# Routing of a token tile in the step of its norm: rows kept per tile, chosen set by compares, slots from max8 on a based count

## The chip, the cores and the metric

One core of a Trainium2 chip (trn2). The metric is the device time of one execution in microseconds, the median of the runs given.

## The reference

A gated linear attention layer over 2 x 512 tokens of 256 features (16 heads of 16, chunks of 64), then a mixture of experts. Cut to what the change touches:

```python
# attention part: o = GLA(x); y = o @ Wo (state S carried over 8 chunks of 64 per sequence)
x1 = layernorm(x + attn)                       # post-norm
scores = softmax(x1 @ gate_w.T)                # 64 experts
topk_w, topk_idx = top_k(scores, 6)
# place of a (token, choice) in its expert's buffer: how many earlier
# choices of the same expert; beyond CAP = 64 it is dropped
pos = arange(T * K) - offsets[sorted_e]
buf_tok[sorted_e, pos] = sorted_tok ; buf_w[sorted_e, pos] = sorted_w
hid = silu(g) * u                              # per expert, I = 96
routed[tok] += (hid @ down_proj) * w
out = layernorm(x1 + routed + shared(x1))      # shared expert, 192 wide
```

## The kernel before, in words

Tokens are taken in 8 tiles of 128 (NT = 8; tile m on 128 partitions). Five engines each run their own in-order queue; between them stand semaphores only. The attention part is a software pipeline that is written out by hand: `run_tiles` calls a `tile_step(i, par)` for each engine with i from -2 to 9, and in step i the engine works on tile i ("now"), prepares tile i+1 ("nxt"), and finishes tile i-1 ("prev") and tile i-2. The order of the calls in each `tile_step` is the order of that engine's queue.

On TensorE a step is: `state` (the chunk sums into PSUM bank PX), `values`, `out_proj` of tile i-1, `queries_keys` of i+1, `attend` and `attend_state` of i (into VO), `count` of tile i-2, `t_x1` of i-1 (transposes of the normed rows into bank X7), `low_rank`, `output_gate`, `scores` of i+1 (into SC), `decay_in`, `t_k`, `t_o` of i (into tA), `logits` of i-1.

The post-norm and routing of a tile m go through all engines:

- VectorE `post_sum` adds the residual with a sum accumulator, `post_mean` divides; ScalarE `ln_std` makes the squared deviations with an accumulator, then Ln and Exp; VectorE `post_norm` writes x1s.
- ScalarE copies x1s to x1_all (`keep_x1`), the transposed rows to x1T and on to x1T_all (`ev_x1`, `keep_x1T`), and, a step later, x1_all to one of two row buffers (`fill_rows`). A row buffer can be filled only when the scatter of the tile two before has landed (the wait on d_scat).
- TensorE makes logits; in the step after, VectorE takes the eight largest and their indices (`top8`, `top8_index`), compares an iota with six indices (`one_hot`, 384 wide), reduces to the chosen set (`selection`), and TensorE's `count` multiplies it with a strict triangle and adds the sum of earlier tiles (sel_acc), into PX[:, 0:64]. `place` and `place_end` pick each choice's position from PX by another 384-wide product and reduction, and form the slot numbers, with an offset of NOWHERE for those over capacity.
- GpSimd `dispatch` issues 6 indirect DMAs per tile, one per choice, which scatter the 128 rows (1096 bytes: x1, six weights, six indices, six destinations) to slot_rows in HBM.

The early shared experts (tiles 0 to 4; `shared_in`, `shared_step`) follow on TensorE, begun inside steps 7 and 8. SP waits for all scatters (`d_scat`), then loads slots of 128 rows for each of 32 pairs of experts (`pair_step`): transpose, gate and up, down, and an indirect scatter to choice_rows. Expert weights are loaded ahead by SP into a ring. Late shared experts and a closing sum and norm follow (`halves`, `stats`, `norm`: bn_stats and bn_aggr on VectorE).

A wait for PX before, in `state` of tile m:

```python
if alive(m - 3, NT):
    pe.wait_ge(s["pm"], m - 2)
```

Lines: every copy of ScalarE is L734, every matmul L447, transposes L455, L473, L555, L687, the indirect scatter of rows L416.

Of the kernel before, what the change touches and what calls it, by code (L numbers as in the profile page):

```python
# [14 lines left out]
P = 128  # L15
# [6 lines left out]
C = 64  # L22
# [8 lines left out]
ROW = HID + 3 * K  # L31
WCOL, ICOL, DCOL = HID, HID + K, HID + 2 * K
# [9 lines left out]
C_ID, C_BLK, C_TRI, C_ONE, C_CAUS, C_SCAN, C_EI, C_D, C_ECOL, C_PAR, C_EPS, C_END = np.cumsum(  # L42
    [0, P, P, P, P, C, KC * P, E, NT * K, NP, 2, 1]).tolist()


def constants():
# [53 lines left out]
def build(nc, consts, x, xT_in, Wq, Wk, Wv, Wg1, Wg2, Wgate, Wo, norm_w, gate_wT, sg_wT, su_wT, sd_wT, gup, down, out):  # L100
# [4 lines left out]
    with ExitStack() as ctx:  # L105
# [27 lines left out]
        eps_col = cst[:, C_EPS:C_EPS + 1]  # L133

# [45 lines left out]
        ysum = sb("ysum", [P, 1])  # L180
        nmean = sb("nmean", [P, 1])
        dev2 = sb("dev2", [P, HID])
        vsum = sb("vsum", [P, 1])
        v_ln = sb("v_ln", [P, 1])
        rstd = sb("rstd", [P, 1])
        x1s = [sb(f"x1s{b}", [P, HID]) for b in range(2)]
        x1T = sb("x1T", [P, KC, P])
        x1_all = sb("x1_all", [P, NT, HID])
        rows = [sb(f"rows{b}", [P, ROW]) for b in range(2)]
        idx_f = sb("idx_f", [P, K])  # L190
# [9 lines left out]
        oh = sb("oh", [P, K, E])  # L200
        sel = sb("sel", [P, E])
        sel_acc = sb("sel_acc", [P, E])
        pm = sb("pm", [P, K, E])
        pos = sb("pos", [P, K])
        over = sb("over", [P, K])
        slot_f = sb("slot_f", [P, K])
        slot_u = [sb(f"slot_u{b}", [P, K], U32) for b in range(2)]
# [14 lines left out]
        base = x1_all  # L222

        cin = [wgu_r[:, 2 * m:2 * m + 2, :, :].rearrange("p a b n -> p (a b n)") for m in range(NT)]
        half_sum = [x1T_all[:, b * K // 2:(b + 1) * K // 2, :].rearrange("p a n -> p (a n)") for b in range(2)]
# [20 lines left out]
        for n in ("ident cst xT0 xT w_low w_val w_gate w_qk w_out w_ffn nw xall fill zero pre prefilled wo_ready low1 "  # L246
                  "lowp low Vp V zp qk absd expd lnd gk Dc ex ab kh qh kbd khTp Kt sc am fc Pp T0 T1 U "
                  "og sq sigm qbd ms msl rs sgt on of oTp oT Wop y mv vs vl rst x1 x1Tp x1T x1c x1Tc lgp lg mx ix nmx es idx oh "
                  "sel wr cum acc pm pos sf slot xrow rec "
# [17 lines left out]
        def run_tiles(body):  # L267

            for i in range(-2, NT + 2):
                body(i, i % 2)  # L270
# [105 lines left out]
        def _(pool):  # L376
# [12 lines left out]
            pool.memset(sel_acc[:, :], 0.0).then_inc(s["pre"], 1)  # L389
# [30 lines left out]
            def tile_step(i, par):  # L420
# [4 lines left out]
                if alive(i - 2, NT):  # L425
                    dispatch(i - 2, par)
# [803 lines left out]
```

## Time and profile before

| | us |
|---|---|
| median of 3 runs | 243.41 (242.36 to 246.04) |
| the profiled execution | 242.73 |
| its span in the profile | 240.9 |
| TensorE busy (matmul) | 215.1 |
| VectorE busy | 148.9 |
| ScalarE busy | 130.6 |
| GpSimd busy | 92.5 |

The profile is of one execution, the times of others. Busy shares are means over stages with different limits, so the stages are read apart: the tile loop ends at about 109.65 us with its last full step, the expert pairs begin at 146.

### The profile page before, as it was taken

The page shows a single profiled execution, that of the slowest core. Times are in us where ns is not written, and L with a number is a line of the kernel's source. Part 1 is how long each engine was busy: PE and PEld are TensorE (multiplying, and loading weights), DVE is VectorE, ACT ScalarE, POOL GpSimd, SP SyncE. Part 2 cuts the span into 40 slices and gives each one's busy share as a digit, 9 for nine tenths or more (in the row PEclk, how much of TensorE's full clock was granted, in tenths as well). Part 3 has the DMA queues.
Part 4 walks back from the last instruction along what each step waited for, and adds up shares of the span by engine and source line. Part 5 has one row for each costly group of instructions (what it writes and reads, how often), then busy time and mean ns, then how long its engine had stood idle before and what let it go on. Part 6 is the DMA issues. An engine that isn't in the chain of part 4 may idle for free.

```text
span 240.9 us, 5239 instructions
## 1 busy us (share of the span) xinstructions
PE 215.1 (89%) x1616; PEld 162.3 (67%) x1616; DVE 148.9 (62%) x578; ACT 130.6 (54%) x395; POOL 92.5 (38%) x120
## 2 busy tenths in 40 slices
PE   3979999999999999989674997998979979897993
PEld 2857878787878887878563884554545546495772
DVE  0237584887879787989845334654555555425794
ACT  2476587787968697884536013555445444412221
POOL 9000006205446271726576750446344454520000
PEclk9999999999999999999976599999999999997999
DMA  5999999999995627211991007489999992239961
GB/s 167 364 353 247 244 182 261 371 417 420 332 300 162 232 95 222 92 46 62 278 302 35 10 1 186 114 244 324 331 321 309 345 332 87 90 107 423 420 251 65
DMA packets 26489, 55.08 MB, mean 229 GB/s; under 512 B 4069, under 2 KB 14043, under 8 KB 26338
## 3 DMA queue, kind: packets, MB, share of 16 engines
q1 hardware_dynamic: 21506, 39.80, 55.3%
q0 software_dynamic: 4960, 14.99, 16.8%
q8 instruction: 12, 0.20, 0.4%
q14 instruction: 11, 0.09, 0.1%
HBM read 34.25 MB, written 22.76 MB: 237 GB/s over the span
## 4 chain that ended last, share of the span: by engine, by line
PE 54%; DMA 19%; DVE 10%; POOL 6%; issue 5%; ACT 4%; SPq 1%; DVEq 0%; POOLq 0%; ACTq 0%
PE VO L447 13%; PE QK L447 10%; DMA choice_rows<-soft,dest 9%; PE tB L447 8%; PE SC L447 7%; POOL slot_rows L416 6%; PE PX L447 5%; DMA slot_rows<-rows,slot_u 4%; DMA wdn_r<-in_down 4%; PE tA L447 3%; DVE x1T_all L1189 3%; PE X L447 2%; DVE Sst L1200 2%; DVE bnf L1194 1%; DMA wg<-in_wg 1%
## 5 line engine op out<-in xcount | busy, mean ns | idle before, releaser
L416 POOL DMA_INDIRECT slot_rows<-rows,slot_u x48 | 48.0, 1000 | 43.1 <-ACT rows L734 27.1
L438 POOL DMA_INDIRECT choice_rows<-soft,dest x32 | 31.1, 972 | 39.2 <-DVE dest L1181 30.8
L447 PEld LDWEIGHTS QK<-xT,wgu_r 128*128 128x128 f32 x128 | 17.0, 209 | 0.8 <-issue 0.4
L447 PE MATMUL QK<-xT,wgu_r 128*128 128x128 f32 x128 | 17.5, 295 | 0.0
L447 PE MATMUL SC<-wgu_r,Kbd 128*128 128x256 f32 x64 | 15.3, 381 | 2.0 <-ACT wgu_r L734 1.4
L447 PE MATMUL QK<-wgu_r,Sst 128*64 128x192 f32 x128 | 13.9, 338 | 1.4 <-DMA wdn_r<-in_down 1.2
L447 PE MATMUL VO<-wdn_r,wgu_r 128*64 128x32 f32 x256 | 14.8, 224 | 0.0
L447 PEld LDWEIGHTS SC<-wgu_r,Kbd 128*128 128x128 f32 x64 | 12.0, 190 | 4.0 <-issue 2.5
L447 PEld LDWEIGHTS VO<-wdn_r,wgu_r 128*64 128x64 f32 x256 | 13.9, 138 | 1.2 <-issue 0.3
L447 PE MATMUL VO<-wgu_r,Sst 128*64 128x192 f32 x128 | 13.9, 338 | 0.5 <-ACT Sst L734 0.5
L966 DVE COPY_PREDICATED wgu_r<-cst,SC 128x1024 f32<-128x1024 int32 x8 | 10.4, 1304 | 6.4 <-PE SC L447 6.3
L734 ACT ACTIVATE wgu_r<-Qh 32x256 f32<-32x256 f32 x32 | 13.1, 411 | 1.7 <-DVE Qh L1029 1.4
L734 ACT ACTIVATE wdn_r<-VO 64x256 f32<-64x256 f32 x32 | 12.1, 378 | 2.0 <-PE VO L447 1.1
L447 PE MATMUL VO<-wgu_r,xT 128*64 128x256 f32 (+1 forms) x128 | 12.7, 337 | 0.0
L408 POOL TENSOR_TENSOR fc<-fa,fb 128x2 f32<-128x2 f32 x16 | 2.9, 206 | 24.4 <-ACT fb L801 24.4
L447 PE MATMUL PX<-wdn_r,Sst 96*64 96x256 f32 x64 | 10.0, 387 | 2.3 <-DVE Sst L1164 2.3
L1013 DVE SCALAR_TENSOR_TENSOR soft<-tB,soft 128x512 f32<-128x512 f32 x8 | 5.4, 680 | 10.4 <-ACT soft L779 10.4
L447 PEld LDWEIGHTS VO<-wgu_r,xT 128*64 128x64 f32 x128 | 8.9, 138 | 3.9 <-issue 2.5
L925 ACT ACTIVATE soft<-PX,wsel 128x256 f32<-128x256 f32 x16 | 7.6, 473 | 6.5 <-PE PX L447 6.5
L1175 DVE SCALAR_TENSOR_TENSOR junk<-late,cst 128x6 f32<-128x6 f32 x32 | 7.2, 224 | 6.2 <-DMA choice_rows<-soft,dest 5.2
L1168 DVE TENSOR_TENSOR Sst<-Sst,QK 128x96 f32<-128x96 f32 x16 | 4.1, 254 | 11.1 <-ACT Sst L919 11.1
L447 PE MATMUL X<-wdn_r,Sst 96*64 96x256 f32 x64 | 10.0, 389 | 1.0 <-DVE Sst L1164 0.9
(161 smaller groups left out, 531.7 us busy)
## 6 DMA issues: line engine op xcount, KB each, us to landing
wgu_r<-in_gup SPq DMA_DIRECT2D x32, 384.0 KB, 6.8
wdn_r<-in_down SPq DMA_DIRECT2D x32, 192.0 KB, 8.1
wgu_r<-choice_rows SPq DMA_DIRECT2D x8, 768.0 KB, 9.0
slot_rows<-filler SPq DMA_DIRECT2D x1, 4384.0 KB, 28.0
late<-slot_rows SPq DMA_DIRECT2D x32, 137.0 KB, 5.6
choice_rows<-zeros POOLq DMA_DIRECT2D x4, 768.0 KB, 12.1
choice_rows<-zeros POOLq DMA_DIRECT2D x2, 1536.0 KB, 13.1
late<-in_x SPq DMA_DIRECT2D x1, 1024.0 KB, 9.5
```

The costliest lines, as they stand in the source:

```text
L408: pool.tensor_tensor(fc[par][:, c, :], a, b, ALU.mult).then_inc(s["fc"], 1)
L416: pool.indirect_dma_start(slots, bass.IndirectOffsetOnAxis(ap=slot_u[par][:, k:k + 1], axis=0), rows[par][:, :], None, bounds_check=last_slot,
L438: pool.indirect_dma_start(parts, bass.IndirectOffsetOnAxis(ap=dest[q][:, :], axis=0), eo[q][:, :], None, bounds_check=last_part, oob_is_er ...
L447: return pe.matmul(o, a, b, start=start, stop=stop, skip_group_check=True)
L734: return act.activation(o, i, ACT.Copy)
L925: act.activation(eo[r][:, :], DNb[q][:, 0:HID], ACT.Copy, scale=wsel[:, r:r + 1]).then_inc(s["ev"], 1)
L966: dve.copy_predicated(Am[:, :, :, :], caus.unsqueeze(1).unsqueeze(1).to_broadcast([P, 4, 4, C]), SC[:, :, :].rearrange("p u (j t) -> p u j ...
L1013: dve.scalar_tensor_tensor(lsg[:, :], tB[:, :], 0.0, z_ln[:, :], ALU.min, ALU.subtract).then_inc(s["gk"], 1)
L1168: dve.tensor_tensor(hid[:, q, :], sg[:, q, :], GUb[q][:, I:2 * I], ALU.mult).then_inc(s["hid"], 1)
L1175: dve.scalar_tensor_tensor(junk[:, :], gx[:, r, ICOL:ICOL + K], ecol, gx[:, r, WCOL:WCOL + K], ALU.is_equal, ALU.mult, accum_out=wsel[:, r ...
L1189: dve.tensor_tensor(half_sum[m % 2][:, :], cin[m][:, 0:K // 2 * HID], cin[m][:, K // 2 * HID:K * HID], ALU.add)\
L1200: dve.tensor_scalar(res[m], CSb[m % 4][:, 0:HID], mvf[:, 0:1], rstdf[:, :], ALU.subtract, ALU.mult)\
```

## The change

The routing of a tile is done in the step of its norm, so there is one step less (i to 8), and it uses other operations:

- The norm's mean and variance come from bn_stats and bn_aggr on VectorE; ScalarE's `ln_std` is Ln and Exp only.
- `post_norm` writes straight into `rows[:, m, 0:HID]`, a row buffer for every tile; x1s, x1_all, x1T and the copies between them are gone; the transposed rows go straight to x1T_all. The constant destination columns are copied once, on GpSimd.
- The chosen set is made by compares with the sixth largest logit (greater, or equal and at an index not above the sixth index).
- sel_acc starts at minus 64 times the expert number and the triangle holds 8192 on its diagonal and minus 1 above it, so that `count` gives 8192 minus the slot number for a chosen expert; a max8 over those that have room gives the slots, largest first. The weight and index of a choice are matched by another key in the pair phase: slots are recognized by their own value (VCOL), 8 more columns in a row.
- The queues of all engines are put in another order.

The core of the diff (of `choose` and `give_places` the new text alone; what they replace are `top8` to `place_end`):

```diff
-ROW = HID + 3 * K
-WCOL, ICOL, DCOL = HID, HID + K, HID + 2 * K
+ROW = HID + 3 * K + 8
+WCOL, ICOL, DCOL, VCOL = HID, HID + K, HID + 2 * K, HID + 3 * K
...
-    c[:, C_TRI:C_TRI + P] = p[:, None] < p[None, :]
+    c[:, C_TRI:C_TRI + P] = NOWHERE * (p[:, None] == p[None, :]) - 1.0 * (p[:, None] < p[None, :])
     c[:, C_ONE:C_ONE + P] = 1.0
+    c[:, C_BOUND:C_BOUND + E] = NOWHERE - CAP * (np.arange(E) + 1)
+    c[0, C_ACC:C_ACC + E] = -CAP * np.arange(E)
+    c[:, C_VCOL:C_VCOL + NP] = NOWHERE - (P * np.arange(NP)[None, :] + p[:, None])
...
-            for i in range(-2, NT + 2):
+            for i in range(-2, NT + 1):
...
+            pool.wait_ge(s["cst"], 16)
+            pool.tensor_copy(rows[:, :, DCOL:DCOL + K], cst[:, C_D:C_D + NT * K].rearrange("p (t k) -> p t k", t=NT))\
+                .then_inc(s["dcol"], 1)
...
-                if alive(i - 2, NT):
-                    dispatch(i - 2, par)
+                if alive(i - 1, NT):
+                    dispatch(i - 1, par)
...
-                if alive(m - 3, NT):
-                    pe.wait_ge(s["pm"], m - 2)
+                if alive(m - 2, NT):
+                    pe.wait_ge(s["v"], m - 1)
...
-                act.wait_ge(s["mv"], m + 1)
-                act.activation(dev2[:, :], y[:, :], ACT.Square, bias=nmean[:, :], accum_out=vsum[:, :]).then_inc(s["vs"], 1)
-                act.wait_ge(s["vs"], m + 1)
-                act.activation(v_ln[:, :], vsum[:, :], ACT.Ln, bias=eps_col, scale=1.0 / HID).then_inc(s["vl"], 1)
+                act.wait_ge(s["mvy"], m + 1)
+                act.activation(v_ln[:, :], mvy[:, 1:2], ACT.Ln, bias=eps_col).then_inc(s["vl"], 1)
...
+            def post_stats(m, par):
                 if first(m):
                     dve.wait_ge(s["xall"], 16)
                 dve.wait_ge(s["Wop"], m + 1)
-                dve.scalar_tensor_tensor(y[:, :], tA[:, 0:HID], 1.0, x_all[:, bass.ds(m, 1), :].rearrange("p a h -> p (a h)"),
-                                         ALU.mult, ALU.add, accum_out=ysum[:, :]).then_inc(s["y"], 1)
-
-            def post_mean(m, par):
+                dve.tensor_tensor(y[:, :], tA[:, 0:HID], x_all[:, m, :], ALU.add).then_inc(s["y"], 1)
                 dve.wait_ge(s["y"], m + 1)
-                dve.tensor_scalar(nmean[:, :], ysum[:, :], -1.0 / HID, None, ALU.mult).then_inc(s["mv"], 1)
+                dve.bn_stats(bny[:, :], y[:, :]).then_inc(s["bny"], 1)
+                dve.wait_ge(s["bny"], m + 1)
+                dve.bn_aggr(mvy[:, :], bny[:, :]).then_inc(s["mvy"], 1)
 
             def post_norm(m, par):
                 dve.wait_ge(s["rst"], m + 1)
-                if alive(m - 2, NT):
-                    dve.wait_ge(s["x1c"], m - 1)
-                dve.tensor_scalar(x1s[par][:, :], y[:, :], nmean[:, :], rstd[:, :], ALU.add, ALU.mult)\
+                dve.tensor_scalar(rows[:, m, 0:HID], y[:, :], mvy[:, 0:1], rstd[:, :], ALU.subtract, ALU.mult)\
                     .then_inc(s["x1"], 1)
...
+            def choose(m, par):
                 dve.wait_ge(s["lg"], m + 1)
                 dve.nop(nofuse=True)
                 dve.max(mx8[:, :], lg[:, :]).then_inc(s["mx"], 1)
                 dve.wait_ge(s["mx"], m + 1)
                 dve.tensor_scalar(nmx[:, :], mx8[:, 0:1], -1.0, None, ALU.mult).then_inc(s["nmx"], 1)
                 dve.max_index(ix8[:, :], mx8[:, :], lg[:, :]).then_inc(s["ix"], 1)
                 dve.wait_ge(s["ix"], m + 1)
+                dve.tensor_copy(rows[:, m, ICOL:ICOL + K], ix8[:, 0:K]).then_inc(s["idx"], 1)
                 dve.wait_ge(s["idx"], m + 1)
+                dve.tensor_scalar(tied[:, :], eiota, rows[:, m, ICOL + K - 1:ICOL + K], None, ALU.is_le).then_inc(s["upto"], 1)
+                dve.wait_ge(s["upto"], m + 1)
+                dve.scalar_tensor_tensor(tied[:, :], lg[:, :], mx8[:, K - 1:K], tied[:, :], ALU.is_equal, ALU.mult)\
+                    .then_inc(s["tied"], 1)
+                dve.wait_ge(s["tied"], m + 1)
+                if alive(m - 1, NT):
+                    dve.wait_ge(s["acc"], m)
+                dve.scalar_tensor_tensor(sel[:, :], lg[:, :], mx8[:, K - 1:K], tied[:, :], ALU.is_gt, ALU.add)\
+                    .then_inc(s["sel"], 1)
+
+            def give_places(m, par):
                 dve.wait_ge(s["es"], m + 1)
                 dve.reciprocal(erec[:, :], esum[:, :]).then_inc(s["rec"], 1)
                 dve.wait_ge(s["cum"], m + 1)
+                dve.tensor_tensor(room[:, :], PX[:, 0:E], bound, ALU.is_gt).then_inc(s["room"], 1)
                 dve.wait_ge(s["rec"], m + 1)
+                dve.tensor_scalar(rows[:, m, WCOL:WCOL + K], e8[:, 0:K], erec[:, :], None, ALU.mult)
+                dve.wait_ge(s["room"], m + 1)
+                dve.tensor_tensor(place[:, :], PX[:, 0:E], room[:, :], ALU.mult).then_inc(s["v"], 1)
+                dve.tensor_tensor(sel_acc, sel_acc, sel[:, :], ALU.subtract).then_inc(s["acc"], 1)
+                dve.wait_ge(s["v"], m + 1)
+                dve.max(rows[:, m, VCOL:VCOL + 8], place[:, :]).then_inc(s["wr"], 1)
+                dve.wait_ge(s["wr"], m + 1)
+                dve.tensor_scalar(slot_u[m][:, :], rows[:, m, VCOL:VCOL + K], -1.0, float(NOWHERE), ALU.mult, ALU.add)\
+                    .then_inc(s["slot"], 1)
```

The new order of the queues (brackets: in that step alone):

- TensorE, step i: `state(i)`, `out_proj(i-1)`, `values(i+1)`, `queries_keys(i+1)`, `attend(i)`, `t_x1(i-1)`, `attend_state(i)`, `low_rank(i+2)`, `output_gate(i+2)`, `logits(i-1)`, `scores(i+1)`, `decay_in(i+2)`, `t_k(i+1)`, [step 7: `shared_in(0)`, `t_o(7)`], [step 8: `shared_in(1)`], `count(i-1)`, `t_o(i)`.
- ScalarE, step i: `ev_o(i-1)`, `soft(i+1)`, `ev_v(i+1)`, `ln_std(i-1)`, `decays(i+1)`, `ev_x1(i-1)`, `spread_q(i+1)`, `gate_in(i)`, `ev_low(i+2)`, `ev_logits(i-1)`, `rms(i)`, [step 7: `ev_o(7)`], `softmax(i-1)`, `ev_k(i+1)`.
- VectorE, step i: `queried_state` and `closing_state` of the two chunks, `log_sigmoid(i+1)`, `post_stats(i-1)`, `decay(i+1)`, `post_norm(i-1)`, `silu_gate(i+1)`, `decayed(i+1)`, `squares(i)`, `gated(i)`, `choose(i-1)`, [step 8: `shared_hidden(0)`, `shared_hidden(1)`], `give_places(i-1)`, `causal(i+1)`.

## Rows read from the trace of the kernel before

**Rows 1.** Busy time by stretch: us, PE, PEld, DVE, ACT, POOL busy, clock, DMA, GB/s

```profile
43.98:57.32 13.34, 13.34 (x116) 11.05 (x116) 11.73 (x40) 10.81 (x35) 1.53 (x4) 1.00 1.02 415
97.34:109.65 12.31, 11.37 (x105) 9.49 (x103) 10.73 (x38) 10.97 (x35) 5.75 (x8) 1.00 0.18 68
109.65:146.00 36.35, 28.53 (x181) 24.22 (x180) 20.70 (x80) 11.77 (x40) 23.08 (x24) 0.81 0.42 122
146.00:240.90 94.90, 83.50 (x604) 54.25 (x604) 51.27 (x262) 38.79 (x116) 31.09 (x32) 0.98 0.75 248
130.70:138.70 8.00, 7.79 (x28) 6.95 (x29) 3.35 (x14) 1.44 (x4) 6.17 (x7) 0.52 0.04 8
```

**Rows 2.** Chain of waits in order: start us, us, engine, tile, line

```profile
31.09 1.13 PE PX L447 x4
...
84.13 0.99 PE PX L447 x4
85.12 1.44 PE VO L447 x12
86.57 1.11 PE tA L447 x4
87.68 1.78 PE QK L447 x16
89.47 2.24 PE VO L447 x38
...
115.78 7.70 DMA slot_rows<-rows,slot_u
...
135.24 0.97 POOL slot_rows L416
...
145.99 0.45 PE tA L687 x2
```

**Rows 3.** Timeline, TensorE, ScalarE, VectorE, steps 0 and 6: start, us, instruction

```profile
27.31 0.38 ACT L738 ACTIVATE sq<-VO 128x256 f32<-128x256 f32 x1
...
29.22 0.42 DVE L961 TENSOR_TENSOR of<-on,sgate 128x256 f32<-128x256 f32 x1
...
90.85 0.32 PE L447 MATMUL VO<-Tst,Qh 128*64 128x128 f32 x1
...
92.13 0.39 PE L555 MATMUL X<-cst,x1s 128*128 128x128 f32 x2
...
91.43 1.67 ACT L734 ACTIVATE wgu_r<-Qh 32x256 f32<-32x256 f32 x4
...
95.20 0.36 ACT L734 ACTIVATE x1T<-X 128x256 f32<-128x256 f32 x1
```

**Rows 4.** Timeline of VectorE, choice of tile 6 and one 64-wide op

```profile
106.14 0.21 DVE L1065 TENSOR_TENSOR sel_acc<-sel_acc,sel 128x64 f32<-128x64 f32 x1
...
118.19 0.42 DVE L961 TENSOR_TENSOR of<-on,sgate 128x256 f32<-128x256 f32 x1
...
119.38 0.56 DVE L1052 TENSOR_TENSOR oh<-cst,idx_f 128x384 f32<-128x384 f32 x1
```

**Rows 5.** Timeline, VectorE and TensorE, around causal and count

```profile
95.96 1.30 DVE L966 COPY_PREDICATED wgu_r<-cst,SC 128x1024 f32<-128x1024 int32 x1 [0.36 <-PE SC L447]
97.16 0.59 DVE L999 SCALAR_TENSOR_TENSOR Tst<-Sst,fc,cst 128x128 f32<-128x128 f32 x2
...
104.97 0.43 PE L447 MATMUL PX<-sel,cst 128*128 128x64 f32 x2
...
105.67 0.56 DVE L1063 TENSOR_TENSOR pm<-PX,oh 128x384 f32<-128x384 f32 x1 [0.61 <-PE PX L447]
```

**Rows 6.** Timeline of VectorE, the closing norm

```profile
224.06 0.43 DVE L1194 BATCH_NORM_STATS2 bnf<-SC 128x6 f32<-128x256 f32 x1 [2.73 <-PE SC L447]
224.53 0.18 DVE L1196 BATCH_NORM_AGGREGATE mvf<-bnf 128x2 f32<-128x6 f32 x1
```

**Rows 7.** Timeline of TensorE, a shared-expert group at the lower clock

```profile
123.92 1.02 PE L447 MATMUL tB<-x1T_all,suT 128*96 128x128 f32 x4
```

More of the change, by code:

```diff
@@ L199, in build @@
         erec = sb("erec", [P, 1])
-        oh = sb("oh", [P, K, E])
+        tied = sb("tied", [P, E])
         sel = sb("sel", [P, E])
[L202 to L207, printed above, removed]
+        room = sb("room", [P, E])
+        place = sb("place", [P, E])
+        slot_u = [sb(f"slot_u{m}", [P, K], U32) for m in range(NT)]
         filler = sb("filler", [P, 2, ROW])
@@ L632, in tile_step @@
                 now, nxt, prev = alive(i, NT), alive(i + 1, NT), alive(i - 1, NT)
-                start, end = isinstance(i, int) and i == -1, isinstance(i, int) and i >= NT - 1
+                start, last, after = i == -1, i == NT - 1, i == NT
                 if now:
                     state(i, par)
+                if prev:
+                    out_proj(i - 1, 1 - par)
                 if nxt and not start:
                     values(i + 1, 1 - par)
-                if prev:
-                    out_proj(i - 1, 1 - par)
                 if nxt:
@@ L668, in tile_step @@
                     t_k(i + 1, 1 - par)
-                if prev and end:
-                    logits(i - 1, 1 - par)
-                if now:
+                if last:
+                    shared_in(0, range(SM))
                     t_o(i, par)
-                if prev and not end:
-                    logits(i - 1, 1 - par)
+                if after:
+                    shared_in(1, range(SM))
+                if prev:
+                    count(i - 1, 1 - par)
+                if now and not last:
+                    t_o(i, par)
             run_tiles(tile_step)
@@ L1137, in tile_step @@
                     decayed(i + 1, 1 - par)
-                if last:
+                if now:
                     squares(i, par)
-                if prev and not after:
-                    post_norm(i - 1, 1 - par)
-                if late:
-                    place(i - 2, par)
-                if now and not last:
-                    squares(i, par)
-                if after:
-                    post_norm(i - 1, 1 - par)
-                if late:
-                    place_end(i - 2, par)
-                if now:
-                    gated(i, par)
+                    gated(i, par)
+                if prev:
+                    choose(i - 1, 1 - par)
+                if after:
+                    shared_hidden(0)
+                    shared_hidden(1)
+                if prev:
+                    give_places(i - 1, 1 - par)
                 if nxt:
```

200 lines of the change are left out of this document (53 added, 147 removed).

## The prediction

> **What bounds the kernel now.** I read the busy shares by stage first [rows 1]. In a middle step of the tile loop TensorE is busy 13.34 of 13.34 us; VectorE has 11.73 of work in it, ScalarE 10.81. The next-to-last step is 12.31 long, the end of the loop with the first shared-expert tiles takes 36.35 (TensorE 28.53 busy, granted clock 0.81 in the mean), the expert pairs and the closing part 94.90. The chain of waits says the same in order [rows 2]: from step 2 on it goes from TensorE piece to TensorE piece, so no other engine is seen in a steady step. After 105 us it leaves TensorE for good: indirect DMAs of GpSimd, then 7.70 us of a landing scatter, then (after the copy that was waiting to reuse a row buffer) the last twelve indirect DMAs, the last six of them from 135.24, their landing and the first slot load, and only then pair 0 at 145.99.
>
> So two places can move: the five TensorE-bound periods and the 36 us after them. Both are touched.
>
> **What is taken away.** Per tile VectorE loses the one-hot compare, the reduction to the chosen set, the product with it and the position sum (four ops of about 0.55 to 0.8 us), and small ones; it gains one 256-wide bn_stats, one bn_aggr, three 64-wide ops for the chosen set, two 64-wide ops and a max8 for the slots. A 64-wide op takes 0.21 [rows 4], bn_stats 0.43 and bn_aggr 0.18 [rows 6]. ScalarE loses three 256-wide copies (0.4 each) and the deviation square with its accumulator read. By work alone VectorE sheds some 1.4 us a tile and ScalarE about 1.9. In a steady step that gives nothing by itself, since neither is the bound. TensorE's own work is unchanged: the same matmuls, in another order.
>
> **What is moved.** A tile's norm, logits, choice and count were spread over two steps with slack of a whole step. Now out_proj of tile i-1 is in step i and so are t_x1, logits, choose and count of the same tile, and count of i-1 stands ahead of t_o of i and of state of i+1 on TensorE's in-order queue. count waits for sel. sel is made by choose, which stands on VectorE behind gated of tile i. And state(i+1) writes the PX bank, from which `place` has to be read first (its wait on "v" is now of the tile counted just before; before it was of pm three tiles back). This closes a loop through three engines once per step. I walk it from the start of state(i), each term from rows:
>
> - TensorE up to t_x1: state 0.99, out_proj 1.11, values 1.44, queries and keys 1.78 [rows 2], attend 1.38 (90.85 minus 89.47) [rows 2, 3]: 6.70.
> - t_x1 0.39, its copy by ScalarE 0.36 [rows 3], two hand-offs of 0.03: 0.81.
> - spread_q, 1.67 [rows 3] and a hand-off of 0.03: 1.70. It stands behind that copy on ScalarE, and gate_in stands behind it.
> - gate_in to the end of gated, 27.31 to 29.64 [rows 3]: 2.33.
> - choose, from the end of gated (118.61) to the start of the op after the index cast (119.38): 0.77 [rows 4]. Three dependent 64-wide ops follow, 0.21 + 0.04, 0.21 + 0.04, 0.21: 0.71.
> - count until VectorE reads its result, 104.97 to 105.67 [rows 5], plus 0.05 for the wait on sel: 0.75.
> - room and place, twice 0.25 [rows 4], and TensorE's wake 0.05: 0.55.
>
> Sum 14.32 us. The second way round the same loop goes through VectorE's queue: give_places 0.95 (priced like [rows 4]), causal 1.20 and the first queried_state 0.64 [rows 5], the rest of the states 1.44, log_sigmoid 0.60, y, bn_stats and bn_aggr 1.14 [rows 6], Ln and Exp 0.42, the three exponentials of decays, which now stand behind ln_std, 1.11, kh and Qh 0.78 (each by the 0.33 to 0.45 between two starts of 256-wide ops), then 1.70, 2.33, 0.77 + 0.71 and 0.75 as above: 14.5. Against 13.34 now. I take 14.4; the bounds are 13.34 (nothing of it shows, TensorE stays the bound) and 15.0 (0.05 more at each of some twelve hand-offs). TensorE would sit idle about 0.7 us in front of count and 0.4 in front of state.
>
> state(1) starts at 31.09 [rows 2] with nothing routed yet, so it stays. From there six periods of 14.4 lead to state(7): 117.5, where it now starts at 109.65. **Cost: 7.8 us** (7.2 to 8.4 between the two walks). The step before state(7) loses most, 2.1 us, since it has less for TensorE to do now (12.31) but the loop is as long there.
>
> What a dependence costs is in the rows too: queried_state, which needs nothing of causal, starts 0.10 us before causal has ended (97.16 against 95.96 + 1.30) [rows 5]; bn_aggr, which needs bn_stats, starts 0.04 after its end (224.53 against 224.06 + 0.43) [rows 6]. So a hand-off on VectorE costs 0.14 us more than a mere place in the queue, and the loop has six or seven of them. The Trainium skill, VectorE: DVE Perf Modes, section "The DRAIN you can't avoid", has an op wait for the one ahead of it to drain whether or not a semaphore stands between, and its rules section counts ops, not semaphores. This case's trace agrees only up to those 0.14 us; taken at its word the rule speaks for a shorter loop than mine, which is rival B.
>
> **The tail.** From state(7) = S now: the last dispatch starts at S + 25.6 (135.24 in [rows 2]). In between stand one more step, and ScalarE's wait of 3.4 us for a scatter of tile 4, in front of everything of tile 6 and 7. With rows kept per tile this wait is gone, and what is late next is the plain chain of tiles 6 and 7. Walked with the same terms: x1(6) at S + 5.8, og(7) 6.9, gated 9.3, sel(6) 10.8, count(6) 11.5, slot(6) 12.5; post_stats(7) is held on VectorE behind give_places(6), so x1(7) at 14.7, its logits on ScalarE at 16.5, sel(7) 18.1. TensorE has shared_in(1) ahead of count(7): four groups at the low clock, each 1.02 and some 0.86 behind the last [rows 7], 16.2 to 19.7, and count(7) to 20.8. The Silu table load (1.28) and both shared_hidden are ahead of give_places(7), but end at about 20.6. Slots at 21.8, dispatch at **S + 21.9**. GpSimd isn't in the way: tile 6 goes out from S + 12.6 and takes 7.68 (six times 1.28). **Gain 3.7 us**, bounds 1.5 (each of the hand-offs through three engines 0.1 longer) and 6 (shared_in(1) at full clock, 0.44 a group, and a quick tile 7; below that GpSimd's 7.68 binds at S + 20.3).
>
> The second thing that must end before pair 0 is the early shared experts on TensorE, 132.0 to 145.3 now, at a granted clock of 0.52 (its lower level, 1.2 GHz) until about 138.7 [rows 1]. It would start at 138 instead of 132; as TensorE is then busy from shared_in(1) on, where now it idles from the last logits to 130.7, I expect the full clock sooner and an end within 1 us of the slot loads. Up to 1.5 us later than they if not.
>
> **No change elsewhere.** The constants grow by 160 columns, 80 KB; the load lands under TensorE's first projections (0 to 0.3 us). Rows of 282 instead of 274 words: 3% on loads of 137 KB, with pairs bound by other transfers. The row constants are copied on GpSimd once, long before dispatch(0); its queue there waits for the prefill until 38 us anyway. The coefficients of tile i+1 stand on GpSimd ahead of dispatch(i-1) and are wanted a step later; the 7.7 us of DMAs are then over. SP's queue waits for y of tiles 2 to 4 and so loads ring weights up to 6 us later, long before they are read; its last five weight pairs wait for og(7) and move 11 us later, to about S + 7 to S + 17; pair 27 is far off. half_sum and base lie elsewhere in memory that is dead by then. Pairs and closing part keep their 94.9 us [rows 1].
>
> **Sum** against the profiled execution (242.73, span 240.90): 242.7 + 7.8 - 3.7 + 0.1 = 246.9. The median of the three runs is 0.7 above that execution; halving this, 247.2.
>
> **Rivals.**
> - A. *TensorE stays the bound.* The loop fits in 13.34 us because choice and count overlap more than I have it. For it: 1.4 us less VectorE work per tile. Against it: 1.0 us would have to go from a sum whose terms are measured starts. Then only the tail is left: 242.7 - 3.7 + 0.1 = 239.1 us, and 238 with the quick tail. Chance 0.12, of which 0.06 is faster by 2%.
> - B. *Hand-offs on VectorE come free.* With six of them at 0.14 less, 0.84 in all, the loop is 13.56; with half of that 14.0. 31.09 + 6 times 13.56 = 112.5, cost 2.8 us, time 241.9; at half 244.3. It is what the skill's rule above would give. Chance 0.18.
> - C. *The tail gives nothing back.* Tile 7 must pass out_proj, norm, logits, choose and count one after another through engines with nothing else to do, and TensorE's clock is at 1.2 GHz for it; give_places(7) sits behind both shared_hidden. It decides when tile 7's chain from count(6) to the dispatch is over 13 us instead of 10.4. Then 242.7 + 7.8 = 250.5, slower by 2.9%. Chance 0.22.
> - D. *The change doesn't advance the last dispatch at all*, because GpSimd's issues (1.28 us each, 48 of them) are the bound. Against: GpSimd is busy 23.08 of 36.35 us there [rows 1] and in the new order has a step less to catch up with. It would end as C. Counted in it.
> - The forecast, 245 to 249: 0.48.
>
> **How the numbers follow.** 2% is about what a measurement of this kernel tells from no change: 238.5 to 248.3. Slower by more: C whole and about a third of the forecast's case, 0.22 + 0.16 = 0.38. Faster by more: 0.06. Within: 0.56. The range is 241.5 to 251.0: it leaves out A (0.12) below and some 0.06 above, and reaches over B and C.
>
> **What would show it.** State of tile 2 at 45.5 and a start of state every 14.3 to 14.5 us after it; TensorE busy under 13.4 us in each, with idle time in front of count (on sel, 0.7) and in front of PX of state (on place, 0.4); VectorE's busy time lower than 11.7 us a step though the step is longer; no wait of ScalarE for slot_rows; the last six indirect DMAs starting 22 us after state(7), near 139.5; pair 0 near 150. I am wrong if the period stays at 13.3 (A), and wrong in the tail if the first pair starts more than 34.5 us after state(7) (C).

## The result and the profile after

The changed kernel takes 256.99 us in the median of four runs (254.68 to 260.84), the kernel before 244.72 beside it (242.36 to 249.32): a ratio of 1.055, 95% interval 1.039 to 1.071. It is slower, and outside the forecast's range (241.5 to 251.0). The profiled execution of the changed kernel took 260.84 us, span 259.0, the longest of the four; the others had spans of 252.3 to 255.8 us. A second profiled one took 254.35 (the ninth experiment). The ratios leave out executions over 1.5% above the fastest of their kernel, the one of 260.84 among them, which beside experiments 5 to 8 leaves three of nineteen of the kernel before, so that the ratio of the plain medians is given there too.

First the busy time by stretch of the changed kernel, in the columns of [rows 1]. The stretches go from one start of `state` to the next, then to the second transposes of pair 0, then to the end.

```profile
31.27:46.71 15.44, 13.87 (x114) 11.10 (x115) 9.83 (x34) 9.71 (x31) 4.99 (x8) 0.99 1.07 262
46.71:63.29 16.58, 15.42 (x115) 12.16 (x115) 11.23 (x37) 9.57 (x30) 6.89 (x8) 0.90 1.02 415
...
96.66:111.66 15.00, 13.84 (x114) 11.07 (x115) 11.12 (x37) 9.56 (x30) 6.27 (x8) 0.99 0.41 138
111.66:128.18 16.52, 13.36 (x103) 10.74 (x103) 11.07 (x37) 9.17 (x28) 6.27 (x8) 0.91 0.14 47
128.18:162.46 34.28, 26.97 (x176) 22.47 (x177) 17.19 (x65) 7.96 (x25) 17.68 (x18) 0.85 0.40 111
162.46:259.00 96.54, 85.08 (x602) 53.42 (x602) 51.12 (x258) 39.06 (x116) 31.36 (x32) 0.96 0.73 244
```

A step was 13.34 us with TensorE busy throughout [rows 1]. Now there are two kinds: 15.0 us at the full clock (one of the middle steps, and nearly the first) and 16.5 to 16.7 at a mean granted clock of 0.90 (four of the six). In both TensorE is idle for 1.16 us (the last, which has less for it to do, for 3.16). In the second of the six steps VectorE has less work than before (11.23 against 11.73) and so has ScalarE (9.57 against 10.81), and neither helps.

The timeline of TensorE in the step at full clock shows where the idle time stands (in brackets: idle time ahead, and what ended it).

```profile
96.66 1.10 PE L447 MATMUL PX<-wdn_r 128*128 128x256 f32 x4 [0.45 <-DVE place L1017]
97.60 1.03 PE L447 MATMUL tA<-wo,oT 128*128 128x256 f32 x4
98.56 1.57 PE L447 MATMUL VO<-wgu_r,xT 128*64 128x256 f32 x16
100.05 2.05 PE L447 MATMUL QK<-xT,wgu_r 128*128 128x128 f32 x16
102.03 1.84 PE L447 MATMUL VO<-wdn_r,wgu_r 128*64 128x32 f32 x32
103.81 0.44 PE L557 MATMUL X<-cst,rows 128*128 128x128 f32 x2
104.18 0.67 PE L447 MATMUL VO<-Tst,Qh 128*64 128x128 f32 x8
...
110.33 0.43 PE L447 MATMUL PX<-sel,cst 128*128 128x64 f32 x2 [0.71 <-DVE sel L1006]
...
111.66 0.76 PE L447 MATMUL PX<-wdn_r 128*128 128x256 f32 x1 [0.45 <-DVE place L1017]
```

It waits for `sel` in front of count and for `place` in front of state, the two waits that the forecast named with 0.7 and 0.4 us. VectorE in the same step, from the end of gated:

```profile
108.18 0.43 DVE L918 TENSOR_TENSOR of<-on,sgate 128x256 f32<-128x256 f32 x1
108.53 0.22 DVE L992 MAX8 mx<-lg 128x8 f32<-128x64 f32 x1
...
109.38 0.26 DVE L999 TENSOR_SCALAR tied<-cst,rows 128x64 f32<-128x64 f32 x1
109.67 0.28 DVE L1001 SCALAR_TENSOR_TENSOR tied<-lg,mx,tied 128x64 f32<-128x64 f32 x1
109.99 0.28 DVE L1006 SCALAR_TENSOR_TENSOR sel<-lg,mx,tied 128x64 f32<-128x64 f32 x1
110.19 0.16 DVE L1011 RECIPROCAL erec<-esum 128x1 f32<-128x1 f32 x1
111.03 0.23 DVE L1013 TENSOR_TENSOR room<-PX,cst 128x64 f32<-128x64 f32 x1 [0.68 <-PE PX L447]
...
111.30 0.22 DVE L1017 TENSOR_TENSOR place<-PX,room 128x64 f32<-128x64 f32 x1
```

Nothing in this piece of VectorE's queue has idle time ahead of it except `room`, which waits for count. So in each step TensorE waits for VectorE and VectorE for TensorE: that is the loop (its part through ScalarE, spread_q to the rms, lies ahead of these lines).

The chain of waits after the tile loop, in the columns of [rows 2]:

```profile
139.08 0.67 PE PX L447 x4
...
144.03 1.11 PE X L447 x4
145.15 3.48 PE tB L447 x16
...
150.46 0.71 issue
151.17 0.98 POOL slot_rows L416
...
157.60 2.11 DMA slot_rows<-rows,slot_u
160.10 2.31 DMA late<-slot_rows
162.46 0.66 PE tB L684 x2
```

This chain goes through the second transposes of pair 0. Pair 0 begins with the first ones, as does the 145.99 of the kernel before [rows 2]; TensorE's timeline has them:

```profile
161.86 0.33 PE L684 MATMUL tA<-cst,late 128*128 128x128 f32 x1 [2.72 <-DMA late<-slot_rows]
```

ScalarE's wait for a scatter [rows 2] is gone. The last dispatch (the first of the last six indirect DMAs) starts 23.0 us after state(7) (151.17 less 128.18) where it was 25.6, and pair 0 33.7 after it where it was 36.3. TensorE is idle for 2.72 us ahead of pair 0, so the early shared experts are not what it waits for.

The 18.1 us between the two profiled executions are then: state(7) 18.5 later (128.18 against 109.65), 2.7 back from there to pair 0, and 2.2 more for the pairs and the closing part (97.1 against 94.9 [rows 1]). Nothing shows that the last belongs to the change: with the same work in it, this part takes 92.7 to 96.7 us in the other profiles of this study, and 93.9 in the second one of the changed kernel.

### The profile page after: what moved, and what is told of

Read it like the earlier page. It is cut to its first block, busy times and chain, and to the rows that moved or that the text cites. A ratio compares the mean times of both kernels' runs of the same rounds, so it can differ in the third digit from the quotient of the medians.

```text
span 259.0 us, 5158 instructions
## 1 busy us (share of the span) xinstructions
PE 225.0 (87%) x1616; PEld 164.5 (64%) x1616; DVE 146.2 (56%) x562; ACT 120.5 (47%) x355; POOL 92.8 (36%) x120
## 4 chain that ended last, share of the span: by engine, by line
PE 45%; DMA 20%; DVE 14%; ACT 10%; issue 5%; SPq 2%; POOL 2%; DVEq 0%; POOLq 0%
PE VO L447 12%; PE QK L447 9%; PE PX L447 7%; DMA wgu_r<-choice_rows 6%; DMA late<-slot_rows 4%; DMA wdn_r<-in_down 4%; ACT wgu_r L731 4%; PE tB L447 4%; DMA choice_rows<-soft,dest 4%; PE tA L447 3%; PE X L447 2%; POOL slot_rows L416 2%; PE tB L684 2%; PE SC L447 1%; SPq L362 1%
## 5 line engine op out<-in xcount | busy, mean ns | idle before, releaser
L731 ACT ACTIVATE wdn_r<-VO 64x256 f32<-64x256 f32 x32 | 12.1, 378 | 16.7 <-PE VO L447 16.4
L447 PE MATMUL QK<-xT,wgu_r 128*128 128x128 f32 x128 | 18.1, 300 | 0.0
L447 PEld LDWEIGHTS QK<-xT,wgu_r 128*128 128x128 f32 x128 | 16.5, 209 | 1.8 <-issue 1.8
L447 PE MATMUL QK<-wgu_r,Sst 128*64 128x192 f32 x128 | 14.8, 355 | 1.5 <-DMA wdn_r<-in_down 1.4
L447 PE MATMUL VO<-wgu_r,Sst 128*64 128x192 f32 x128 | 14.6, 351 | 1.3 <-DMA wdn_r<-in_down 1.3
L447 PE MATMUL PX<-wdn_r 128*128 128x256 f32 x32 | 12.5, 529 | 2.9 <-DVE place L1017 2.7
L447 PEld LDWEIGHTS VO<-wdn_r,wgu_r 128*64 128x64 f32 x256 | 13.9, 138 | 1.5 <-issue 0.7
L447 PE MATMUL VO<-wgu_r,xT 128*64 128x256 f32 (+1 forms) x128 | 13.3, 349 | 0.0
L923 DVE COPY_PREDICATED wgu_r<-cst,SC 128x1024 f32<-128x1024 int32 x8 | 10.4, 1306 | 3.5 <-PE SC L447 3.4
L447 PE MATMUL tA<-wo,oT 128*128 128x256 f32 x32 | 12.2, 523 | 0.0
L910 DVE TENSOR_REDUCE ms<-sq 128x16 f32<-128x256 f32 x8 | 3.4, 420 | 15.5 <-ACT sq L735 15.5
L447 PEld LDWEIGHTS QK<-wgu_r,Sst 128*64 128x64 f32 x128 | 8.4, 144 | 5.1 <-issue 2.1
```

Source lines behind the costliest of these rows:

```text
L447: return pe.matmul(o, a, b, start=start, stop=stop, skip_group_check=True)
L731: return act.activation(o, i, ACT.Copy)
L910: dve.tensor_reduce(ms[:, :], sq[:, :].rearrange("p (h d) -> p h d", d=D), AX.X, ALU.add).then_inc(s["ms"], 1)
L923: dve.copy_predicated(Am[:, :, :, :], caus.unsqueeze(1).unsqueeze(1).to_broadcast([P, 4, 4, C]), SC[:, :, :].rearrange("p u (j t) -> p u j ...
```

## The experiments

Each was timed beside the kernel before. The medians of the kernel before were 243.4 us beside the first four, 244.2 beside the next four and 243.8 beside the last two. S is the start of state(7). Spreads are lowest to highest.

**1. Work for TensorE in the stall.** Four transposes into an unused part of a bank, ahead of count, once y is there:

```diff
+            def fill(i):
+                pe.wait_ge(s["y"], i)
+                for n in range(4):
+                    pe.transpose(tA[:, 256:384], ident, ident)
...
+                if prev and now and not last:
+                    fill(i)
                 if prev:
                     count(i - 1, 1 - par)
```

> Edit: four extra 128x128 transposes of the identity (some 0.9 us of TensorE work a step, into a part of a bank that is overwritten next) stand ahead of count in each steady step, so that TensorE doesn't sit idle there. They change no result. Theory (the loop sets a period of 15.0 us, and the stall it makes lets TensorE's granted clock fall to 0.5 for some microseconds of most steps, which costs 1.5 us more in each): with the gap filled the granted clock stays at 1.00 in the steady steps, all six periods from state(1) to state(7) are 15.0 to 15.3 us, state(7) begins near 122 instead of 128.2, and the time is 4 to 7 us below the changed kernel's, 250 to 253 us. Rival (the lengthening is all hand-offs, and the clock is a symptom that costs nothing, as TensorE isn't the bound): 0.9 us of work a step more changes nothing or adds up to 0.2 us a step, 257 to 258 us.

Measured: 254.51 us (251.61 to 257.54), ratio 1.048 (1.036 to 1.060). Busy time by stretch of this kernel, the second and the fourth step:

```profile
46.49:61.49 15.00, 14.28 (x119) 11.53 (x119) 11.30 (x37) 9.56 (x30) 6.81 (x8) 1.00 1.02 417
...
76.48:91.58 15.10, 14.28 (x118) 11.52 (x119) 11.21 (x37) 9.51 (x30) 6.27 (x8) 1.00 0.47 146
```

All later steps are 15.0 to 15.1 us long, none at 16.6. TensorE does 0.44 us more a step, and state(7) starts at 121.57 instead of 128.18. The wait for sel is about 0.3 us instead of 0.7 and the period is that of the undisturbed step: the loop sets 15.0, and the rest was the clock. Period, clock and state(7) came as expected; the time did not quite, 254.5 where 250 to 253 was expected, 2.5 below the changed kernel and not 4 to 7 (its first profile had more falls than the second; see experiments 9 and 10).

**2. Count and places one step later**, with choose left where the change put it:

```diff
+                if now and alive(i - 2, NT):
+                    count(i - 2, par)
...
-                if prev:
+                if last or after:
                     count(i - 1, 1 - par)
```

and the same for give_places on VectorE, the dispatch on GpSimd and the two waits on "v" and "U".

> Edit: the changed kernel with count, give_places and dispatch of a tile moved back into the step after its choice, behind attend_state as before, for tiles 0 to 5; tiles 6 and 7 stay as in the change. All else of the change stays: the compares, max8, bn_stats, rows per tile. Theory (the loop through choose, count and place is the cause): TensorE is the bound again, period 13.3 to 13.5 us, granted clock 1.00, state(7) at about 110, pair 0 some 34 us after it; time 240 to 242 us, against 243 to 245 before. Rival 1 (the new operations or the earlier out_proj and t_x1 are the cause, through some other wait): period stays over 14.3 us, time over 249. Rival 2 (the tail gives nothing back): state(7) at 110 but pair 0 36 us after it, 244 to 245 us.

Measured: 248.75 us (246.21 to 250.66), ratio 1.019 (1.008 to 1.030). A line of TensorE's timeline of this kernel:

```profile
73.01 1.13 PE L449 MATMUL PX<-wdn_r 128*128 128x256 f32 x4 [0.26 <-ACT wdn_r L735]
...
87.07 1.13 PE L449 MATMUL PX<-wdn_r 128*128 128x256 f32 x4 [0.25 <-ACT wdn_r L735]
```

The steps are 14.05 us at full clock: both waits of the loop are gone and a small one for ev_k has come (0.25 us, it stands behind softmax, which waits for `nmx`). TensorE is busy the other 13.8, with the matmuls that took 13.34 [rows 1]; experiment 7 says what of that is the order's. In the tail the dispatches of tiles 5, 6 and 7 run without a gap, the last starts at S + 25.7 and pair 0 at S + 36.5: of the 7.2 us that the late count saves up to state(7) (114.40 against 121.57 in experiment 1) it gives back 2.8 there, to GpSimd's queue. The expectation missed: period 13.3 to 13.5 and 240 to 242 us were expected, 14.05 and 248.75 came. That the loop is cut is shown, by the two waits; that nothing else of the change costs time is not shown by this run, but by experiment 6. Of the tail the second rival was right, it gave nothing back here.

**3. Count in a bank of its own**, so that state need not wait for `place`:

```diff
-                if alive(m - 2, NT):
-                    pe.wait_ge(s["v"], m - 1)
...
-                mm(PX[:, 0:E], tri, sel[:, :], True, False)
-                mm(PX[:, 0:E], ones, sel_acc[:, :], False).then_inc(s["cum"], 1)
+                mm(X7[:, 320:320 + E], tri, sel[:, :], True, False)
+                mm(X7[:, 320:320 + E], ones, sel_acc[:, :], False).then_inc(s["cum"], 1)
```

> Edit: count's result goes into free columns of bank X7 instead of PX, so that state of the next tile doesn't wait for place to have read it. Count still stands ahead of t_o and waits for sel. Theory: of the loop only the last part goes, 0.45 us of idle time in front of state; the wait for sel, 0.7 us, stays, and VectorE's way round the loop (give_places, causal, states) stays too. Period 14.6 to 15.0 us where the clock holds; whether the clock still falls decides the rest: 250 to 256 us. Rival (the PX wait is the whole loop): period 13.4 to 13.8, time 241 to 245.

Measured: 251.12 us (247.52 to 252.94), ratio 1.037 (1.026 to 1.048). TensorE's timeline of this kernel, from count to the next state:

```profile
103.95 0.44 PE L447 MATMUL X<-sel,cst 128*128 128x64 f32 x2 [0.82 <-DVE sel L1003]
104.22 0.39 PE L447 MATMUL X<-cst 128*128 128x64 f32 x2
104.44 0.39 PE L473 MATMUL tA<-cst,of 128*128 128x128 f32 x2
104.67 1.03 PE L447 MATMUL PX<-wdn_r 128*128 128x256 f32 x4
```

State follows without a wait, the wait for sel is left, and a step takes 14.70 us, of which TensorE is busy 13.67. All steps hold the full clock. Taking 0.45 us of idle time away shortened the step by only 0.3, since the wait for sel stays and grows from 0.71 to 0.82: the way round through sel, count and t_o is still closed.

**4. The kernel before with row and slot buffers of its own for every tile**, the tail's part of the change alone:

```diff
-        rows = [sb(f"rows{b}", [P, ROW]) for b in range(2)]
+        rows = [sb(f"rows{b}", [P, ROW]) for b in range(NT)]
...
-                if alive(m - 2, NT):
-                    act.wait_ge(d_scat[par], half(m - 2, par, K * 16))
```

> Edit: the kernel before with a row buffer and a slot buffer for every tile instead of two, so that neither ScalarE nor VectorE waits for a scatter to land before reusing one. Nothing else of the change. Theory (that wait, 3.4 us of ScalarE in front of tiles 6 and 7, is the part of the end of the loop that can be had alone): the last dispatch starts 1.5 to 3 us earlier, since out of that wait GpSimd's queue of tile 6 or TensorE's early shared experts come next; 241 to 243 us against 243 to 245. Rival (what is behind the wait is as late anyway): no change, within 0.5 us.

Measured: 242.88 us (240.36 to 245.97, ten runs), ratio 0.996 (0.990 to 1.001). The wait of 7.70 us in [rows 2] is gone and the last dispatch starts at 134.27 instead of 135.24. GpSimd's timeline of this kernel says why so little:

```profile
118.79 0.97 POOL L416 DMA_INDIRECT slot_rows<-rows,slot_u  x1 [1.93 <-DVE slot_u L1076]
120.06 1.13 POOL L416 DMA_INDIRECT slot_rows<-rows,slot_u  x1 [0.30 <-issue]
...
134.27 0.97 POOL L416 DMA_INDIRECT slot_rows<-rows,slot_u  x1 [0.31 <-issue]
```

From 118.79 on there is no gap longer than 0.31: eighteen indirect DMAs of 1.28 us each follow one another. The row buffer was the wait that ended last, and the issue of the DMAs the next, 1 us behind. That is less than the 1.5 to 3 us expected.

**5. Choose ahead of gated on VectorE:**

```diff
                     squares(i, par)
+                if prev and now:
+                    choose(i - 1, 1 - par)
+                if now:
                     gated(i, par)
```

> Edit: in the changed kernel VectorE does choose of tile i-1 ahead of gated of tile i (in the 0.6 us in which it waits for ScalarE's rms) instead of behind it. Theory (a loop through gated, choose, count, place): sel is ready 0.6 to 1.2 us earlier, count with it, while gated and so t_o come later but have slack behind count; the period falls from 15.0 to 13.9 to 14.6 us and, the gap in front of count being shorter, the granted clock holds: state(7) near 118, time 247 to 251. Rival (the loop is not through choose but through VectorE's whole queue, where order doesn't matter): period stays within 0.2 us of 15.0, or of 16.6 where the clock falls, time 254 to 257.

Measured: 248.48 us (246.47 to 251.30), ratio 1.026 (1.004 to 1.048), by medians 1.018. Two lines of TensorE's timeline:

```profile
100.24 0.33 PE L447 MATMUL PX<-sel,cst 128*128 128x64 f32 x2
...
101.46 1.10 PE L447 MATMUL PX<-wdn_r 128*128 128x256 f32 x4 [0.44 <-DVE place L1017]
```

Count no longer waits for sel in the steady steps (0.30 us in the last one); the wait for `place` is left. TensorE is busy 13.58 of 14.03 us, and the clock stays full. state(7) starts at 114.98, where 118 was expected.

**6. The new operations in the old order.** bn_stats, the compares, max8, rows and slots per tile as in the changed kernel, every queue in the order of the kernel before (one step more between norm and count):

```diff
-            for i in range(-2, NT + 1):
+            for i in range(-2, NT + 2):
...
-                if alive(m - 2, NT):
-                    pe.wait_ge(s["v"], m - 1)
+                if alive(m - 3, NT):
+                    pe.wait_ge(s["v"], m - 2)
```

> Edit: all new operations of the change (compares, max8, bn_stats, rows per tile, no copies of x1) in the old order of all queues, with the routing of a tile ending two steps after it. Theory (the order made the loss, the operations only save work on engines that don't bound): period 13.3 us, state(7) at 109.7, and the tail a little shorter than in the kernel before, as no copy or scatter is waited for; GpSimd's queue of tiles 5 to 7 without a gap is next, last dispatch at about 133 to 134; 240.5 to 242.5 us. Rival (the new operations themselves cost, for example bn_stats in front of decayed): period over 13.6, time over 244.

Measured: 241.27 us (239.21 to 243.41), ratio 1.007 (0.996 to 1.018), by medians 0.988: no difference is shown. Busy time by stretch of this kernel, and its last dispatch:

```profile
84.11:97.45 13.34, 13.34 (x117) 11.05 (x115) 10.73 (x38) 9.54 (x30) 6.41 (x9) 1.00 0.48 156
97.45:109.31 11.86, 11.38 (x105) 9.51 (x103) 9.82 (x36) 9.42 (x29) 5.05 (x8) 1.00 0.15 57
```

```profile
132.13 0.98 POOL L416 DMA_INDIRECT slot_rows<-rows,slot_u  x1 [0.30 <-issue]
```

The period is 13.34 again, to the hundredth, with 0.7 to 1.3 us less work on VectorE (by step, against the same step of the kernel before) and 1.3 on ScalarE in it. The last dispatch starts at S + 22.8, earlier than in the changed order. So the whole loss is in the order, none in the operations.

**7. Experiments 3 and 5 together.**

> Edit: the edits of the own bank and of choose ahead of gated together in the changed kernel. Theory: the two take away different parts of one loop, so they add: period 13.8 to 14.2 us, where TensorE's own queue in its new order (about 13.8) becomes the bound; state(7) near 115, time 244 to 247. Rival (VectorE's way round through give_places, causal and the states is as long): period 14.4 to 14.7, no better than either alone, time 248 to 251.

Measured: 243.67 us (242.89 to 244.59), ratio 1.010 (1.000 to 1.020), by medians 0.998. state(7) at 112.92, no wait for place, and none for sel but one of 0.30 us in the last of the six steps. Both are better than the theory (244 to 247 us, near 115). By stretch, the second and the fourth step:

```profile
45.25:58.62 13.37, 13.37 (x117) 10.95 (x115) 10.97 (x36) 9.54 (x29) 6.82 (x8) 1.00 1.02 418
...
72.21:85.90 13.69, 13.61 (x116) 11.20 (x115) 11.28 (x37) 9.53 (x29) 6.27 (x8) 1.00 0.65 207
```

In the first of them TensorE has no idle time, and the new order takes it 13.37 us: the matmuls cost in the new order what they cost in the old. The 13.84 of the changed kernel, 13.67 of experiment 3 and 13.58 of experiment 5 are then 0.47 more with both waits, 0.30 with the one for sel, 0.21 with the one for place: each stall costs some tenths beside its idle time, where the row of matmuls breaks off and starts again. In the timelines the 0.47 lies there: `t_k` ahead of the wait for sel takes 0.44 instead of 0.28 until the next group starts, count behind it 0.28 instead of 0.17, and t_o and state around the other wait 0.38 and 0.94 instead of 0.25 and 0.87. Experiment 2's 13.8 has the same around its wait of 0.25 us and around count, which stands elsewhere there. Two edits with no change in the work give back 15.3 of the 18.5 us at state(7), 6.6 of them the clock's.

**8. Experiment 6 with the count of tile 5 earlier in the last step**, the one attempt at a version that beats both:

```diff
                 if last:
+                    give_places(i - 2, par)
                     squares(i, par)
...
                 if last:
+                    softmax(i - 2, par)
                     gate_in(i, par)
```

> Edit: the kernel with the new operations in the old order, and in step 7 alone count and give_places of tile 5 (and its softmax) ahead of the shared-expert tile and of squares of tile 7. Theory (behind tile 5's slots GpSimd's queue of 18 indirect DMAs of 1.28 us each is what leads to pair 0): dispatch of tile 5 starts near 115.7 instead of 118.7, the last one near 131, pair 0 near 142 to 143; time 238 to 240.5 us, faster than the kernel before by 1 to 2%. Rival (TensorE's early shared experts at the low clock end as late as now): pair 0 at 144 to 145.5, time 241 to 242.

Measured: 241.81 us (239.45 to 243.66), ratio 0.995 (0.988 to 1.001), by medians 0.990. The dispatch of tile 5 starts at 116.69 as in experiment 6 and the last at 132.14: it is not earlier, since the end of choose stands behind post_stats(6) and gives sel(5) only at 114.2. No version of this study is shown faster than the kernel before.

**9 and 10. The changed kernel again, and experiment 1 again, side by side.**

> The changed kernel itself once more, on one chip with the next run. Its first profiled execution was the longest of four (260.84 us against 254.68 to 257.71) and had four of six steps with the lower clock, 1.5 us each. Theory: that belongs to the kernel. A new profile again shows two or more of the steps from tile 1 to tile 7 at 16.5 us and a granted clock of about 0.90, the others at 15.0, state of tile 7 between 124 and 128, median 255 to 258. Rival: it was a property of that one execution; the new profile shows all six at 15.0, state of tile 7 at 121.5, and the median is that of the next run within 1 us, near 254.

> Four more identity transposes on TensorE ahead of count in each steady step, as in the first experiment, beside the changed kernel on the same chip. Theory: the clock holds, six periods of 15.0, state of tile 7 at 121.5, and the median lies 2 to 4 us below that of the changed kernel. Rival: the medians are alike within 1 us, and the clock's falls in the one profile of the changed kernel cost its median nothing.

Measured: 256.77 us (254.35 to 260.66, six runs) and 254.04 (251.33 to 256.42, six runs). Ratios 1.069 (1.059 to 1.079) and 1.058 (1.050 to 1.067), by medians 1.053 and 1.042. The first of the two, by stretch:

```profile
46.40:63.03 16.63, 15.48 (x114) 12.07 (x115) 11.18 (x37) 9.54 (x30) 6.86 (x8) 0.90 1.02 408
63.03:78.03 15.00, 13.85 (x114) 11.09 (x115) 11.12 (x37) 9.56 (x30) 6.26 (x8) 1.00 0.70 235
...
108.12:124.76 16.64, 13.48 (x103) 10.61 (x103) 11.08 (x37) 9.16 (x28) 6.29 (x8) 0.90 0.14 46
158.49:252.40 93.91, 83.81 (x604) 52.92 (x604) 51.48 (x262) 38.85 (x116) 31.36 (x32) 0.98 0.74 251
```

Two of the six steps fell to the lower clock here, four in the first profile; with the fill none, in both of its profiles. The medians differ by 2.7 us here, side by side, and by 2.5 between the first measurements of the two kernels, which were not. The mean granted clock over a whole execution lies at 0.934 to 0.960 in the ten executions of the changed kernel and at 0.951 to 0.980 in the ten with the fill. The ranges overlap, so the size of it is uncertain; that the falls belong to the kernel is shown. Both expectations came out.

## Why the prediction was wrong

**What held.** TensorE stopped being the bound in the steady steps, the loop is the one that was walked, and both of its waits are on the engine, in front of the instruction and nearly of the size foreseen. Experiments 3 and 5 take one each away and experiment 7 both, and the period follows. Rival A (13.34) is out.

**First failing step: the terms of the loop, 14.32 and 14.5, taken as 14.4; measured 15.00.** Each term at full clock, from the two timelines above and ScalarE's: TensorE up to t_x1 7.15 (walked: 6.70), to spread_q 0.75 (0.81), spread_q 1.70 (1.70), gate_in to gated 2.35 (2.33), choose up to the cast 0.77 (0.77), its last three ops 0.89 (0.71), count until it is read 0.76 (0.75), room, place and wake 0.63 (0.55). They sum to 15.00.

Two thirds of the 0.68 between the first walk and the measurement is in TensorE's piece. Attend was sized at 1.38, from its start to the first matmul of attend_state. In the kernel before the two overlap in the records [rows 3]: their sum of 2.24 [rows 2] was right, the cut between them was not. In the new order t_x1 stands behind the whole of attend, 1.78. Queries and keys took 1.98 instead of 1.78, against which state and out_proj side by side took 0.20 less. "TensorE's own work is unchanged" was right as a sum (13.37 in experiment 7), so what the piece up to t_x1 has more, the rest of the step has less; but only that piece is on the loop. "TensorE busy under 13.4 us" was not (13.84): a stall adds to the busy time too. The other third is three ops of 0.26 to 0.28 that were priced by a row of 0.21 of another form [rows 4].

Six periods with 0.6 too little in each, and 0.5 by a later start and a longer first step: 4.1 us at state(7) (121.6 instead of 117.5), where the fill puts it. 15.0 was the upper bound that the forecast gave the period, for 0.05 more at each hand-off; the hand-offs are not where it came from. By itself this step brings the forecast to the upper edge of its range (247.2 and 4.1), not far beyond it.

What by work alone was to be saved was taken too large as well: VectorE has 0.2 to 0.5 us less in a full step (forecast 1.4) and ScalarE 1.2 (1.9). Nothing hung on it, as neither engine is the bound. Two figures of the working are off by 0.2: with 14.32 the lower cost is 7.4 and not 7.2, and rival B at half comes to 244.5 and not 244.3.

**Second failing step: no price for the clock in the steady steps.** The forecast spoke of TensorE's clock only for the tail. In steps of 1.16 us idle time it fell to its lower level in four of six, and in two of six in the other profile. One-us stretches of the changed kernel from the end of one such step on:

```profile
46.00:47.00 1.00, 0.55 (x4) 0.34 (x3) 0.89 (x7) 0.70 (x2) 0.00 (x0) 0.74 1.00 414
47.00:48.00 1.00, 1.00 (x3) 0.82 (x3) 1.00 (x2) 0.94 (x3) 0.04 (x1) 0.50 1.00 404
...
50.00:51.00 1.00, 1.00 (x12) 0.73 (x11) 1.00 (x3) 0.00 (x0) 0.69 (x2) 1.00 0.97 406
```

The granted clock is 0.50 (1.2 GHz) for some three us right behind the two waits (1.12 and 0.45 us in this step), and back at 1.00 (2.4 GHz) by 50. That costs 1.6 us of the step (16.63 less 15.00), all of it on the path, since the loop starts with TensorE's 7.15 us: 6.6 us at state(7) in the first profile, 3.2 in the second. The Trainium skill, TensorE: Matmul & The Clock Gate, Part 1, has the clock gated down by default and released by activity; the trace agrees so far as it goes: experiment 1 only adds activity, and its two profiles show 1.00 in every step.

**Third: the tail gave 2.6 us up to the last dispatch, not 3.7.** The row wait went as foreseen, and it is not rival C, which has pair 0 34.5 us or more behind state(7): it is 33.7 in both profiles, where the forecast had 32.6. From count(6) to the last dispatch it took 11.4 us, where the forecast had 10.4 and rival C over 13. x1(7) came at S + 14.6 (walked: 14.7). Slots were written by S + 22.2 (walked: 21.8), and GpSimd took another 0.7 to start ("issue" in the chain above), which had no term, though the kernel before has it too:

```profile
126.86 0.71 issue
127.58 0.97 POOL slot_rows L416
```

Rival D is half true: in the changed order GpSimd waits for slots (2.27 us ahead of the last dispatch), as I had it, but experiments 2, 4, 6 and 8, where tiles reach it sooner or together, all end in its unbroken run of DMAs. And the tail's gain doesn't need the new order at all: S + 22.8 in experiment 6.

**Rival B** (hand-offs on VectorE come free) is out. In the timeline of VectorE above, `sel`, which needs the `tied` ahead of it, starts 0.32 us behind it, while the reciprocal, which needs nothing of `sel`, starts 0.20 behind `sel`, an op of the same form and length (0.28) as that `tied`. So a hand-off costs 0.12 us here, close to the 0.14 that the forecast read from wider ops. The Trainium skill, VectorE: DVE Perf Modes, section "The DRAIN you can't avoid", has the semaphore between two ops cost nothing extra; the 64-wide ops here don't agree, by these 0.12 us.

**Sum.** Against the 246.9 forecast for a profiled execution, the first one is 13.9 us longer: 4.1 for the loop's terms, 6.6 for the clock, 1.0 from state(7) to pair 0, 2.2 in the pairs and the closing part. The second one is 7.4 longer: 4.1, 3.2 and 1.1, less 1.0 in the pairs and the closing part. So the last term changes its sign from one execution to the other, and the clock's changes its size; the other two stay. The direction was right and so was the loop, while the clock's part in the steady steps was missing; and with 0.56 on "within 2%" the sum was taken for safer than a walk of eight terms over three engines is, each of them in a surrounding that the change was to alter.

## What to carry to other kernels

Before pulling a side chain into the same step as its source, ask whether it closes a loop through in-order queues: what counts then is not the busy share of any engine but the walk once round, and one instruction moved in one queue (choose ahead of gated, 1 us a step) or one bank more is worth more than all the work saved. Cut a term of such a walk only where the instruction that ends it really ended; where two groups overlap in the records, take their sum. When TensorE changes from fully busy to repeatedly waiting, look for a price of the clock on top of the idle time, and try a few idle-time matmuls against it.

## What the runs showed of the hardware

- Stalls of 0.7 to 1.1 and 0.45 us, less than 1 us apart, once in a step of 15 us, were enough for TensorE's clock to fall in some steps and not in others of one execution. With one of the two stalls left, 0.82 us (experiment 3) or 0.44 (experiment 5), it never fell in the steady steps of their profiles.
- The same matmuls of a step take 13.37 us without a break and 13.58 to 13.84 with one or two waits among them, idle time not counted. Attend and attend_state back to back take 2.24 us, with a transpose between them 1.78 and 0.59 besides the transpose.
- An indirect DMA of 128 rows costs GpSimd 1.28 us, 0.97 busy and 0.30 between, in unbroken runs of eighteen, and starts 0.7 us after the slots are there. In experiments 2, 4, 6 and 8 this queue is the limit of the tail; in the changed order it still waits 2.27 us for slots.
- A 64-wide op on VectorE that needs the one ahead starts 0.12 us later than one that doesn't.
